# Perceiver block on 8 cores: GpSimd's Wo subtraction behind two normalised groups, one ternary comparison behind the second maxima

### Which function is being tuned?

```python
x = x + xattn(layernorm(x), context, mask, W_q, W_k, W_v, W_o, b_o)   # 8 heads, 2048 context rows of 384
x = x + attn(layernorm(x), Wq, Wkv, Wo)                               # 16 heads of 64, 128 tokens, per batch entry
x = x + ffn(layernorm(x), w_gate, w_up, w_down)                       # ternary weights

def attn(h, Wq, Wkv, Wo):
    q = h @ Wq;  k, v = split(h @ Wkv)
    score = einsum('ibnd,jbnd->ijbn', q, k) / 8
    prob = softmax(score, axis=1)          # over the tokens of one position
    return einsum('ijbn,jbnd->ibnd', prob, v) @ Wo

def weight_quant(w):                       # one of three values by two comparisons
    scale = 1 / clip(mean(abs(w)), 1e-5)
    return clip(round(w * scale), -1, 1) / scale
```

### Which lines change?

GpSimd's subtraction for Wo waits, beside its high part, until two groups of probabilities have been normalised. The seventh comparison pair of the down weights goes from ahead of the two copies of transposed probabilities to behind the maxima of groups 2 and 3.

```diff
@@ GpSimd
             pool.wait_ge(wo2_hi_done, 1)
+            pool.wait_ge(pn_done, 2)
             nc.gpsimd.tensor_tensor(wo2_lo[:], wo2_s[:], f32(wo2_hi[:]), ALU.subtract).then_inc(wo2_lo_done, 1)
@@ VectorE
             normalise2(0)
             normalise2(1)
-            compare(2 * PIECES + 6)
             copy_probs2(0)
             copy_probs2(1)
             maxima2(2)
             maxima2(3)
+            compare(2 * PIECES + 6)
             dve.wait_ge(v2_ps, 2)
             tc(v2[:, 512:1024], bank[7][:]).then_inc(v2_dve, 1)
             normalise2(2)
```

### What does the profiler show before the change?

How to read it: one execution, slowest core, us unless ns; L and a number is a source line. 1 busy time by engine, 2 the same in 40 slices (tenths; PEclk the granted TensorE clock), 3 DMA queues, 4 the chain that set the end, 5 groups by cost and what they waited for, 6 DMA issues and landing times.

```text
span 329.7 us, 4282 instructions; the slowest of 8 cores (323.3 to 329.7 us)
## 1 busy us (share of the span) xinstructions
PE 296.4 (90%) x1574; PEld 239.5 (73%) x1574; DVE 206.1 (63%) x319; ACT 172.2 (52%) x300; POOL 86.2 (26%) x33
## 2 busy tenths in 40 slices
PE   7699887999998999899998799688989995999895
PEld 6587665977976778697796687666768994679662
DVE  2167433653559869876346997987448737736593
ACT  2265555686762657559576177474460653140232
POOL 1022440352054065025216306400000389000000
PEclk9968886888888888888889999999799999569999
DMA  6998998897976799699577599633999700000000
GB/s 166 243 345 290 329 323 260 254 290 156 333 236 168 239 258 281 212 268 297 181 214 219 163 272 253 242 128 124 275 328 332 250 2 0 0 0 2 0 0 34
DMA packets 23492, 65.66 MB, mean 199 GB/s; under 512 B 1552, under 2 KB 4256, under 8 KB 23472
## 3 DMA queue, kind: packets, MB, share of 16 engines
q1 hardware_dynamic: 23472, 65.39, 65.1%
HBM read 65.12 MB, written 0.26 MB: 198 GB/s over the span
## 4 chain that ended last, share of the span: by engine, by line
PE 64%; DVE 19%; DMA 8%; issue 4%; SPq 2%; ACT 1%; POOL 0%; DVEq 0%; ACTq 0%
PE bank L413 14%; DMA mlp_raw<-gate_t 5%; PE bank L348 5%; PE bank L389 5%; PE bank L391 5%; PE bank L390 5%; DVE ctxT_odd_lo L817 5%; PE bank L495 4%; DMA wk_s<-wk_t 3%; PE bank L401 3%; DVE tern L864 3%; PE bank L423 3%; PE bank L425 3%; PE bank L424 3%; PE bank L586 2%
## 5 line engine op out<-in xcount | busy, mean ns | idle before, releaser
L308 POOL TENSOR_TENSOR ctx_lo<-ctx_raw,ctx_hi 128x1536 fp32r<-128x1536 f32 x14 | 50.6, 3614 | 29.1 <-ACT ctx_hi L662 29.1
L806 DVE TENSOR_TENSOR ctxT_lo<-bank,ctxT_hi 128x512 fp32r<-128x512 f32 x48 | 31.7, 688 | 34.2 <-ACT ctxT_hi L636 34.0
L413 PE MATMUL bank<-ctx_raw,pT_odd 128*128 128x384 f32 x128 | 50.3, 542 | 0.0
L636 ACT CAST ctxT_hi<-bank 128x512 fp32r<-128x512 f32 x48 | 27.1, 589 | 42.2 <-PE bank L348 42.2
L389 PE MATMUL bank<-ctxT_hi,qk_hi 128*128 128x512 f32 x96 | 43.7, 455 | 2.6 <-DVE ctxT_odd_lo L817 2.0
L303 POOL TENSOR_SCALAR bias<-mask_s 128x2048 bf16<-128x2048 uint8 x8 | 15.2, 1900 | 110.1 <-DMA mask_s<-mask 96.8
L391 PE MATMUL bank<-ctxT_hi,qk_lo 128*128 128x512 f32 x96 | 40.4, 421 | 0.0
L817 DVE TENSOR_TENSOR ctxT_odd_lo<-ctxT_raw,ctxT_hi 128x1536 fp32r<-128x1536 f32 x16 | 36.4, 2277 | 1.4 <-ACT ctxT_hi L656 1.4
L413 PEld LDWEIGHTS bank<-ctx_raw,pT_odd 128*128 128x128 f32 x128 | 26.0, 213 | 15.4 <-issue 9.8
L348 PE MATMUL bank<-ident,ctx_raw 128*128 128x128 f32 x192 | 30.4, 302 | 7.2 <-DVE ctxT_lo L806 5.9
L348 PEld LDWEIGHTS bank<-ident,ctx_raw 128*128 128x128 f32 x192 | 25.1, 154 | 11.8 <-issue 8.0
(11 more groups left out here) (142 smaller groups left out, 535.4 us busy)
## 6 DMA issues: line engine op xcount, KB each, us to landing
ctx_raw<-ctx SPq DMA_DIRECT2D x32, 768.0 KB, 6.0
ctxT_raw<-ctx_t SPq DMA_DIRECT2D x16, 768.0 KB, 8.2
mlp_raw<-gate_t SPq DMA_DIRECT2D x8, 512.0 KB, 9.9
mlp_raw<-up_t SPq DMA_DIRECT2D x8, 512.0 KB, 6.1
mlp_raw<-down_t SPq DMA_DIRECT2D x8, 512.0 KB, 4.5
mask_s<-mask SPq DMA_DIRECT2D x8, 256.0 KB, 6.8
wq_s<-wq SPq DMA_DIRECT2D x1, 2048.0 KB, 18.2
wk_s<-wkv SPq DMA_DIRECT2D x1, 2048.0 KB, 21.9
```

Of the source, the lines that this page charges most:

```text
L308: nc.gpsimd.tensor_tensor(ctx_lo[:, s % RAW], ctx_raw[:, s % RAW], f32(ctx_hi[:, s // 2 % 2]), ALU.subtract).then_inc(ctx_lo_done, 1)
L413: last = mm(to, pT_odd[:, t * P:(t + 1) * P], ctx_raw[:, s % RAW, t, :], start=False, stop=(q == NQ - 1 and t == KT - 1))
L636: cp(ctxT_hi[:, 0, k, :], ctxT_bank[n % 2][:]).then_inc(ctxT_hi_done, 1)
L806: tt(ctxT_lo[:, k, :], ctxT_bank[n % 2][:], f32(ctxT_hi[:, 0, k, :]), ALU.subtract).then_inc(ctxT_lo_done, 1)
```

### What were the times without the change?

| what | value |
|---|---|
| device time, median of 3 runs | 325.0 us (324.46 to 328.77) |
| span of the profiled execution (no time of its own is listed) | 329.7 us, slowest of 8 cores (323.3 to 329.7) |
| spans of cores 0 to 7 | 323.3, 326.8, 329.7, 323.9, 326.6, 326.3, 325.6, 326.5 us |
| mean granted TensorE clock, cores 0 to 7 | 0.918, 0.912, 0.877, 0.889, 0.877, 0.877, 0.876, 0.885 |
| busy: PE, DVE, ACT, POOL | 296.4, 206.1, 172.2, 86.2 us |
| Wo subtraction on POOL (L324), core 2 / core 5 | 8.897 / 8.842 us, started 271.48 / 270.49 |
| one comparison pair on DVE (L864, L866), core 5 | 0.75 + 1.28 us |
| normalising, DVE L922, longest on cores 2, 4, 7 / on cores 1, 3, 5, 6 | 6.23, 6.22, 6.23 / 0.69 us |
| Wo product (L569 to L571, 48 matmuls), core 2 | 298.31 to 304.2 us, at granted clock 1.00 |

### Did it help?

Change in run time: +1.8%.

The changed kernel took 330.95 us (median of 4 executions, 329.56 to 333.81), the kernel before beside it 325.35 us (median of 4, 324.46 to 328.77). The ratio is 1.018 with a 95% interval of 1.0132 to 1.0228: slower by 1.8%, with the interval on both sides of 2%. The range of 326.5 to 337.0 holds the time.

What follows compares the result with a forecast made beforehand. The second attention's chain between TensorE and VectorE, stopped by GpSimd's subtraction, was taken as the bound. On cores like 5 and 6, 325.0 + 4.9 + 3 = 332.9, rounded to 333.0 us, range 326.5 to 337.0.

Steps and rivals of the forecast that it cites:

- the subtraction stops VectorE: Second attention: GpSimd's 8.9 us subtraction stops VectorE and so the chain; on core 2 a 0.69 us normalising takes 6.23.
- the copy of V comes 4.9 us later: Second attention, cores like 5: third maxima's scaling waits to 292.1, so V's second-half copy starts near 294.9, not 290.01 us.
- the half clock behind the new gap adds 3 us: TensorE's clock halves behind its new idle, over part of the Wo product and the transposes: an estimated +3 us.
- other cores gain but lose most of it again to the clock: Cores 2, 4 and 7: the copy comes some 5 us earlier, but the clock drop moves to later products, eating most.
- cores such as 5 and 6 set the end: Cores like 5 and 6, only some tenths of a us shorter before, set the changed kernel's end at 332.9 us.
- the forecast sum: On cores like 5 and 6: +4.9 us for the later copy and +3 for the half clock, added to 325.0.
- The comparison pair that was moved: Second attention on VectorE: the moved comparison's 2.0 us stand behind the stopped scaling, ahead of the copy of V's second half.

### Why was the prediction right, and where it wasn't?

The prediction was slower, 333.0 us; it is slower, 330.95 beside 325.35, by 1.8%, and whether by more than 2% stays open. The main cause is that GpSimd's 8.9 us subtraction, moved behind the second normalising, now stops VectorE between the third maxima and their scaling. The scaling took 5.6 us in place of 0.17 on every core, V's second half was copied 11.76 us behind the second normalising where it had been 6.5 to 6.8 on cores 3, 5 and 6, and TensorE idled 5.0 us. With this subtraction cut to an eighth (1.27 us, the rest of Wo's low part left out) and nothing else of the schedule touched, the copy came after 7.07 us, TensorE's wait was 0.3 us, and the kernel ran at 0.9945 (0.9857 to 1.0033) of the time before.

The cores fall into two kinds. On some the V weights arrive late (ScalarE waits 0.18 to 2.41 us for their DMA, and on the others not at all), and VectorE computes the low part of the second attention's input (xn2T) in 0.69 us, ahead of GpSimd's earlier subtraction, the one for V, or level with it; on the others that subtraction is 0.3 us ahead and the low part takes 9.33 us. Call them early and delayed cores. In the profile before, cores 2, 4 and 7, whose normalising was stopped, were early, and cores 3, 5 and 6 were delayed; cores 0 and 1, also early, ran at a low clock and are left out.

- That the subtraction stops VectorE, and doesn't just slow it: right. What was stopped changed with the order (normalising, scaling, comparison), and each stopped instruction ended within its own usual length behind the subtraction's end. Copies and maxima out of PSUM were not stopped. The Trainium skill, "SBUF — State Buffer", section "Who interferes with whom", says that VectorE and GpSimd share one port pair as an exclusive lock, that VectorE wants it with two SBUF inputs or in a two-port mode, and that whoever is first keeps it for the whole instruction. The traces agree: 9.79 us for a comparison with two SBUF inputs, 0.69 for a reduction out of PSUM; and where the low part of xn2T started within 0.02 us of GpSimd's V subtraction on core 2 of the kernel before, it took 0.69 us and the subtraction 9.42 in place of 8.9.
- That the copy of V comes 4.9 us later behind the second normalising on cores such as core 5: right in size (6.78 to 11.76, +4.98). Overlooked was a credit on these delayed cores: the early subtraction had stopped the first scaling there (6.15 us on core 5), and without that the second normalising came 1.2 us earlier on four of the six (29.7 us behind the second layer norm in place of 30.9).
- That the half clock behind the new gap adds 3 us, over part of the Wo product: the term that was mis-sized. The clock did fall, but was back at 1.00 before the Wo product (core 0) or in its first 1.5 us, so that the product took 6.0 us as before on three of the delayed cores and 6.5 to 6.7 on the other three. With matmuls in the gap that kept the clock at 1.00, the stretch between the transposes and the Wo product was 3.07 us in place of 3.9 to 4.7 and the product 6.0, so the term is 0.8 to 2.2 us. The half clock lasted 3 to 7 us here; behind the gap of core 2 of the kernel before, which served as the model, it had lasted 13.
- That other cores gain but lose most of it again to the clock: half right. The cores whose normalising had been stopped reached V's copy some 5 us earlier (core 4: 34.7 us behind the second layer norm in place of 39.9), the clock took back 1.3 to 1.7, and 2.5 to 4 us stayed.
- The sum on the delayed cores: 5.0 later, less 1.2 on four of them (0.4 less on core 6, 0.2 more on core 5), plus 0.8 to 2.2 for the clock, makes 4.6 to 6.8 us; measured in the traces 4.5 to 6.8 over core 5 of before.
- That cores such as 5 and 6 set the end: they do after the change. In the profile of the change and in all five other traces that hold the moved whole subtraction and both kinds of core, the slowest core is a delayed one. But adding the loss to 325.0 took them for nearly the slowest before, only tenths of a us behind. That held for their spans beside cores 4 and 7, while core 2 was 3 to 4 us longer. From the second layer norm to the end they took 74.0 us where the early ones took 75.9 to 76.4. Measured against those, the delayed cores of the changed kernel are 2.1 to 4.9 us longer, and not 4.5 to 6.8. That the time rose by 5.6 us is near the forecast sum in part by luck.
- The comparison pair that was moved: moved alone, it costs nothing, and the kernel ran at 0.9917 (0.9854 to 0.9979). Behind the stopped scaling its 2.0 us do stand on the chain, as the forecast counted them, but its old place is worse: with the wait alone and the pair there, the pair's second half was the one stopped (9.79 us) and V's copy came after 13.2 us.

What stays open is how large the loss is in the time, apart from the trace. Two kernels that take 1 to 2 us off the chain (the whole change with matmuls keeping the clock up in the gap; the whole change with the scalings of the later groups on ScalarE) came out even with the kernel before (1.0007 and 0.9973), though in their traces the delayed cores still took 77.7 to 78.7 us, 4 us more than delayed cores before and 1.3 to 2.8 more than early ones. A second timing of the whole change, at a low clock for every kernel, gave 337.7 beside 335.3 us, within their scatter. The share of each kind of core differs from one execution to the next (6 of 8 delayed in the profile of the change, 3 of 8 with the clock kept up and with the scalings on ScalarE, 3 of 8 before), as it hangs on when the V weights arrive; that this moves the slowest core's time was argued, not shown.

### What carries over to other kernels?

In these traces a long GpSimd subtraction on SBUF was a barrier for VectorE's instructions with two SBUF inputs and for its scalings and comparisons with one, however small they were. Before moving such an instruction, list what VectorE will want to run in its new place, down to four-element scalings. Shortening it to 1.27 us removed the loss here; splitting it was not tried. Read a stage on every core: one row that is short on some cores and long on others splits them into kinds, and a change that helps one kind can lengthen the other, which then sets the time. Compare the lengthened cores with those that were the longest in the stage before, not only with themselves. A gap's price in clock should be measured behind that very gap.

### What did the runs show of the hardware?

- The stretch of half clock behind like gaps differed much: behind 4.4 us of idle it lasted from 280 to about 293.4 us on core 2 of the kernel before, behind 5.0 us of idle it lasted 3.3 us on core 0 and about 7 us on core 3 of the changed one. One line each of windows of core 2 before and core 0 after:

```profile
280.00:293.00 13.00, 12.02 (x38) 9.03 (x38) 6.58 (x11) 4.50 (x18) 0.38 (x1) 0.50 0.00 0
```

```profile
292.40:295.70 3.30, 3.07 (x16) 2.77 (x18) 1.81 (x4) 1.28 (x3) 0.00 (x0) 0.51 0.00 0
```

- A reciprocal of four numbers per partition, SBUF to SBUF, took 0.17 us inside the subtraction on core 2 of the kernel before (at 274.49, the subtraction from 271.48 to 280.38), where a scaling of four numbers on the changed kernel's core 0 was stopped for 5.61.
- Each matmul call on fp32 operands of 128 columns that was put into TensorE's gap stood as two rows: 40 calls were 80 rows and 9.2 us, 20 calls 40 rows and 4.73 us.
- The size of VectorE's instruction was no protection: a scaling of four numbers per partition took 5.61 us in place of 0.17, and a comparison of 1024, once the scalings ran on ScalarE, 4.88 in place of 0.75.
